# Keys of 55 units turned by VectorE blocks and device memory instead of TensorE

**Profiler page.** One profiled execution on the slowest core, in us unless ns is written; L12 is line 12 of the kernel. 1 busy time (PEld: TensorE's weight loads), 2 busy tenths in 40 slices (PEclk: granted clock), 3 DMA queues, 4 the chain that ended last, 5 costly groups with the idle time before them and its releaser, 6 DMA issues. The chain is left out here.

```text
span 1063.7 us, 18632 instructions
## 1 busy us (share of the span) xinstructions
PE 1029.7 (97%) x5968; PEld 889.7 (84%) x5968; DVE 705.0 (66%) x1428; ACT 531.7 (50%) x1964; POOL 474.7 (45%) x450
## 2 busy tenths in 40 slices
PE   6899999999999999999999999999999999898998
PEld 5798889999899998999989999778777877677877
DVE  6766666767667676676766767754344667889852
ACT  3665455555555555555555545533223445555521
POOL 4544555565554655545455443400013337576511
PEclk9999999999999999999999999999999999999999
DMA  8445666677777767777775554275022156333401
GB/s 289 136 129 157 198 200 191 198 212 201 223 206 215 203 205 222 212 203 228 214 218 166 179 160 148 92 231 145 1 62 63 45 143 159 96 89 90 110 11 40
DMA packets 182134, 167.19 MB, mean 157 GB/s; under 512 B 48337, under 2 KB 133857, under 8 KB 182037
## 3 DMA queue, kind: packets, MB, share of 16 engines
q1 hardware_dynamic: 176676, 148.31, 48.8%
q0 software_dynamic: 4496, 16.91, 5.2%
q10 hardware_dynamic: 864, 0.79, 0.3%
HBM read 103.70 MB, written 49.80 MB: 144 GB/s over the span
## 5 line engine op out<-in xcount | busy, mean ns | idle before, releaser
L829 POOL TENSOR_TENSOR rms<-msq,half_neg 128x4 f32<-128x4 f32 x64 | 79.6, 1243 | 267.4 <-DVE msq L729 267.4
L456 PEld LDWEIGHTS bank<-wqkv,kvT 128*128 128x128 f32 x1536 | 192.4, 191 | 5.1 <-issue 0.5
L436 PE MATMUL bank<-wqkv,kvT 128*128 128x512 f32 x768 | 194.7, 402 | 1.0 <-DVE bank L737 0.6
L456 PE MATMUL bank<-wqkv,kvT 128*128 128x256 f32 x1536 | 194.6, 283 | 0.3 <-issue 0.3
L502 PE MATMUL bank<-wo,aoT 128*128 128x512 f32 x768 | 190.6, 397 | 0.3 <-DVE aoT L671 0.3
L436 PEld LDWEIGHTS bank<-wqkv,kvT 128*128 128x128 f32 x768 | 140.8, 190 | 30.3 <-issue 0.8
L502 PEld LDWEIGHTS bank<-wo,aoT 128*128 128x128 f32 x768 | 139.6, 188 | 26.7 <-DVE aoT L671 0.7
L618 ACT ACTIVATE prob<-bank,nmax 128x128 f32<-128x128 f32 x256 | 90.4, 365 | 51.4 <-DVE nmax L691 51.4
L658 ACT ACTIVATE aoT<-bank 128x512 fp32r<-128x512 f32 x64 | 38.2, 597 | 121.0 <-PE bank L523 121.0
L832 POOL TENSOR_TENSOR pT<-pR,pT 128x512 fp32r<-128x512 f32 x64 | 82.1, 1283 | 15.3 <-ACT pT L607 15.3
L625 ACT ACTIVATE qB<-bank 128x128 f32<-128x128 f32 x256 | 67.3, 278 | 40.6 <-PE bank L436 33.6
(11 more groups left out here) (165 smaller groups left out, 1969.9 us busy)
## 6 DMA issues: line engine op xcount, KB each, us to landing
q_turn<-qB SPq DMA_DIRECT2D x64, 256.0 KB
qT<-q_turn SPq DMA_DIRECT2D x64, 256.0 KB, 3.6
p_turn<-pB SPq DMA_DIRECT2D x64, 256.0 KB, 2.1
pR<-p_turn SPq DMA_DIRECT2D x64, 256.0 KB, 3.3
qS<-qhl SPq DMA_DIRECT2D x32, 256.0 KB, 3.9
wo_raw<-in_L_xattn_Wo_dram SPq DMA_DIRECT2D x30, 256.0 KB, 3.1
wqkv_raw<-in_L_xattn_Wq_dram SPq DMA_DIRECT2D x29, 256.0 KB, 2.9
wload<-w_gu SPq DMA_DIRECT2D x20, 256.0 KB, 3.4
```

Of the source, the lines that this page charges most:

```text
L436: mm = pe.matmul(b_q[:, :], kvT[:, l, kt, p, 1:3, :], wqkv[:, par, r, kt, 0:QW], start=(kt == 0 and n == 0), stop=(kt == KT - 1 and n == 2))
L456: mm = pe.matmul(kv_bank(st, 0)[:, b * 256:(b + 1) * 256], kvT[:, l, kt, p, 2 * b:2 * b + 2, :], wqkv[:, par, r, kt, QW:QKV], start=(kt == ...
L829: pool.tensor_tensor(rms[:, 0:4], msq[:, 0:4], half_neg[:, 0:4], ALU.pow).then_inc(s_rq, 1)
```

**Old kernel.**

| | us |
|---|---|
| median of 3 runs | 1063.4 (1063.34 to 1063.94) |
| the profiled execution, its own time | 1065.54 |
| its span in the profile | 1063.7 |
| PE busy | 1029.7 (97%) |
| DVE busy | 705.0 (66%) |
| ACT busy | 531.7 (50%) |
| POOL busy | 474.7 (45%) |
| one step in the middle of the first stage (304.68 to 314.88, from one store of the probabilities to the next) | 10.20 |
| DMA share from 132 to 480 us | 0.72 |

**Reference program.**

```python
kv = jnp.concatenate([context, latents], axis=1)      # 16 x 128 x 512; latents = layernorm(x)
q = (latents @ Wq)  # 32 heads of 128
k = (kv @ Wk)       # 8 heads of 128
v = (kv @ Wv)
q = rms_norm(q, q_norm_w); k = rms_norm(k, k_norm_w)
qg = q.reshape(bsz, KV_HEADS, groups, q_len, HEAD_DIM)
scores = jnp.einsum('bhgqd,bhkd->bhgqk', qg, k) / np.sqrt(HEAD_DIM)
probs = softmax(scores)
out = jnp.einsum('bhgqk,bhkd->bhgqd', probs, v) ... @ Wo
```

**Patch.** From unit 9 on (`BY_PE = 9`) the keys take the route of the queries: VectorE scales them into PSUM bank 2 and transposes their blocks into `kB`, SyncE's queue stores `kB` to `k_turn` in the same step, and loads it back into `kR` in the next one, behind the probabilities' store and the weights' load; ScalarE copies `kR`, scaled, to `kT`. The first nine units keep TensorE's transposes. ScalarE's sums of squares of the keys write their unused products elsewhere. The pieces of the 4-bit weights are unpacked half a step later, and their loads, stores and gathers move with them. Some semaphores are merged.

```diff
+        BY_PE = 9
+        k_turn = nc.dram_tensor("k_turn", (G, P, 2 * 32), F32).ap()
...
 # SyncE, step
                     blocks_out(sp, p_turn, pB[:, :, :, :]).then_inc(s_p_out, 16)
                 if st.j >= 1:
                     weight_load(st.j - 1)
+                if st.has(1 + BY_PE, UNITS - BY_PE):
+                    sp.wait_ge(s_k_out, st.done(1 + BY_PE, 16))
+                    wait(sp, s_kT, st.done(2))
+                    blocks_back(sp, kR[:, :, :, :], k_turn).then_inc(s_k_back, 16)
                 sp_stores(sp, st.j)
...
                     blocks_back(sp, pR[:, :, :, :], p_turn).then_inc(s_p_back, 16)
+                if st.has(BY_PE, UNITS - BY_PE):
+                    sp.wait_ge(s_kB, st.done(0))
+                    wait(sp, s_k_back, st.done(1 + BY_PE, 16))
+                    blocks_out(sp, k_turn, kB[:, :, :, :]).then_inc(s_k_out, 16)
                 sp_loads(sp, st.j)
...
 # TensorE, step
-            if st.has(1, UNITS):
+            if st.has(1, BY_PE):
                 pe.wait_ge(s_kn, st.done(1))
                 wait(pe, s_kT, st.done(2))
                 for b in range(2):
-                    mm = pe.transpose(turn_bank(st)[:, b * P:(b + 1) * P], kn[:, b, :], ident[:, :])
-                mm.then_inc(s_tk, 1)
+                    mm = pe.transpose(b_kn[:, b * P:(b + 1) * P], plain_keys[:, b, :], ident[:, :])
+                mm.then_inc(s_kB, 1)
...
 # ScalarE, step
             if st.has(0, UNITS):
+                unused = kR[:, :, :, :].rearrange("p e b t -> p (e b t)") if st.j <= BY_PE else b_kn[:, 256:512]
                 act.wait_ge(s_kv, st.done(0))
                 wait(act, s_kms, st.done(1))
+                wait(act, s_kB, st.done(1))
                 for b in range(2):
-                    act.activation(ksq[:, b, :], by_key(kv_bank(st, 0))[:, b, 0:HD], ACT.Square,
+                    act.activation(unused[:, b * HD:(b + 1) * HD], by_key(kv_bank(st, 0))[:, b, 0:HD], ACT.Square,
                                    accum_out=ssq[:, 4 + b:5 + b]).then_inc(s_ksq, 1)
...
                 w_hi(act, 0, (2,))
+            if st.has(1 + BY_PE, UNITS - BY_PE):
+                act.wait_ge(s_k_back, st.done(1 + BY_PE, 16))
+                wait(act, s_s, st.done(2))
+                act.activation(kT[:, :, :].rearrange("p b (a t) -> p a b t", a=G), kR[:, :, :, :], ACT.Copy,
+                               scale=wqk[:, 3:4]).then_inc(s_kT, 1)
...
 # VectorE, step
+            if st.has(BY_PE, UNITS - BY_PE):
+                if st.j == BY_PE:
+                    dve.wait_ge(s_kB, BY_PE)
+                    dve.wait_ge(s_kT, BY_PE)
+                dve.tensor_tensor(b_kn[:, 0:256].rearrange("p (e b d) -> p e b d", e=G, b=2),
+                                  by_key(kv_bank(st, 0))[:, :, 0:HD].rearrange("p b (d e) -> p e b d", e=G),
+                                  rms[:, 4:6].unsqueeze(1).unsqueeze(3).to_broadcast([P, G, 2, 32]),
+                                  ALU.mult).then_inc(s_kn, 1)
+                dve.wait_ge(s_kn, st.done(0))
+                wait(dve, s_k_out, st.done(1 + BY_PE, 16))
+                dve.transpose(kB[:, :, :, :].rearrange("p e b t -> p (e b t)"), b_kn[:, 0:256]).then_inc(s_kB, 1)
...
 # 4-bit weights
         def store_step(c):
-            return done_step(c) + c % 2
+            return done_step(c)
...
-            return FIRST + (3 * c + 2) // 2
+            return FIRST + (3 * c + 3) // 2
...
             if where in ("exp", "rq"):
-                o = 2 * (j - FIRST) + (where == "rq")
+                o = 2 * (j - FIRST) - (where == "exp")
                 if 0 <= o < 3 * CHUNKS:
                     dequant(dve, *divmod(o, 3))
```

More of the change, by code:

```diff
@@ L125, in block_kernel @@
         qB = sb("qB", [P, G, G, 32], F32, s0b)
-        ksq = sb("ksq", [P, 2, HD], F32, s0b)
+        kR = sb("kR", [P, G, 2, 32], F32, s0b)
         pB = sb("pB", [P, G, G, 32], F32, s0b)
-        kn = sb("kn", [P, 2, HD], F32, s0b)
+        kB = sb("kB", [P, G, 2, 32], F32, s0b)
         qT = sb("qT", [P, G, G, 32], F32, s0b)
@@ L239, in block_kernel @@
             sem(f"s_{n}") for n in ("qms", "kms", "qn", "kn", "vlo", "max", "plo", "pn", "aolo", "acc"))
-        s_qB, s_tk, s_pB = sem("s_qB"), sem("s_tk"), sem("s_pB")
-        s_q_out, s_p_out = sem("s_q_out"), sem("s_p_out")
-        s_q_back, s_p_back = sem("s_q_back"), sem("s_p_back")
+        s_qB, s_kB, s_pB = sem("s_qB"), sem("s_kB"), sem("s_pB")
+        s_q_out, s_k_out, s_p_out = sem("s_q_out"), sem("s_k_out"), sem("s_p_out")
+        s_q_back, s_k_back, s_p_back = sem("s_q_back"), sem("s_k_back"), sem("s_p_back")
         s_rq, s_rk = sem("s_rq"), sem("s_rk")
@@ L246, in block_kernel @@
         b_kv = (bank[3], bank[1])
-        b_n = bank[5]
+        b_n, b_kn = bank[5], bank[2]
+        BY_PE = 9
         q_turn = nc.dram_tensor("q_turn", (G, P, P), F32).ap()
+        k_turn = nc.dram_tensor("k_turn", (G, P, 2 * 32), F32).ap()
         p_turn = nc.dram_tensor("p_turn", (G, P, P), F32).ap()
+        plain_keys = kB[:, :, :, :].rearrange("p e b t -> p (e b t)").rearrange("p (b d) -> p b d", b=2)
         STEPS0 = UNITS + 4
-        def turn_bank(st):
-            return bank[2] if st.j < UNITS else b_q
         def unit(st, lag):
@@ L416, in pe_first @@
         def pe_first(pe):
-            pe.wait_ge(s_const, 4)
+            pe.wait_ge(s_const, 7)
             pe_tokens(pe, 0)
@@ L505, in pe_step0 @@
             if st.j == UNITS:
-                pe.wait_ge(s_kn, UNITS - 1)
+                pe.wait_ge(s_kB, UNITS)
                 pe.wait_ge(s_vlo, UNITS - 1)
@@ L633, in act_step0 @@
                 x2_hi(act, 1)
-            if st.has(1, UNITS):
-                act.wait_ge(s_tk, st.done(1))
+            if st.has(1, BY_PE):
+                act.wait_ge(s_kB, st.done(1))
                 if st.j == 1:
                     act.wait_ge(s_idx_n, 2)
-                act.activation(kT[:, :, :], turn_bank(st)[:, 0:256].rearrange("p (b k) -> p b k", b=2), ACT.Copy,
+                act.activation(kT[:, :, :], b_kn[:, 0:256].rearrange("p (b k) -> p b k", b=2), ACT.Copy,
                                scale=wqk[:, 3:4]).then_inc(s_kT, 1)
             if st.has(0, UNITS):
+                unused = kR[:, :, :, :].rearrange("p e b t -> p (e b t)") if st.j <= BY_PE else b_kn[:, 256:512]
                 act.wait_ge(s_kv, st.done(0))
                 wait(act, s_kms, st.done(1))
+                wait(act, s_kB, st.done(1))
                 for b in range(2):
-                    act.activation(ksq[:, b, :], by_key(kv_bank(st, 0))[:, b, 0:HD], ACT.Square,
+                    act.activation(unused[:, b * HD:(b + 1) * HD], by_key(kv_bank(st, 0))[:, b, 0:HD], ACT.Square,
                                    accum_out=ssq[:, 4 + b:5 + b]).then_inc(s_ksq, 1)
@@ L747, in dve_step0 @@
                 dve.wait_ge(s_rk, st.done(0))
-                wait(dve, s_tk, st.done(1))
-                dve.tensor_tensor(kn[:, :, :], by_key(kv_bank(st, 0))[:, :, 0:HD],
+            if st.has(0, BY_PE):
+                wait(dve, s_kB, st.done(1))
+                dve.tensor_tensor(plain_keys[:, :, :], by_key(kv_bank(st, 0))[:, :, 0:HD],
                                   rms[:, 4:6].unsqueeze(2).to_broadcast([P, 2, HD]), ALU.mult).then_inc(s_kn, 1)
+            if st.has(BY_PE, UNITS - BY_PE):
[9 more added lines that the diff above has]
+                dve.transpose(kB[:, :, :, :].rearrange("p e b t -> p (e b t)"), b_kn[:, 0:256]).then_inc(s_kB, 1)
             if st.j in BEHIND:
@@ L858, in ln_apply @@
                               ALU.subtract, ALU.mult).then_inc(s_xn, 1)
-        s_blank = sem("s_blank")
         s_param, s_zi = sem("s_param"), sem("s_zi")
@@ L945, in sp_tables @@
         def sp_tables(sp, kinds):
-            sp.wait_ge(s_blank, 2)
+            sp.wait_ge(s_const, 6)
             for k in kinds:
@@ L1015, in sp_loads @@
                 quantized_load(sp, 0)
+            if j == FIRST:
                 quantized_load(sp, 1)
@@ L1058, in gather_row @@
             for c in range(CHUNKS):
-                if j != (FIRST - 1 if c < 2 else done_step(c - 2)):
+                if j != (FIRST - 1 + c if c < 2 else done_step(c - 2)):
                     continue
@@ L1264, in dve_between @@
             if j == TABLES + 2 and where == "end":
-                dve.wait_ge(s_blank, 3)
+                dve.wait_ge(s_const, 6)
                 dve.tensor_scalar(shift[:, :], pid[:, :], 7, 2, ALU.bitwise_and, ALU.logical_shift_left).then_inc(s_idx_n, 1)
@@ L1385, in block_kernel @@
         s_cx, s_kq = sems("s_cx", 2), sems("s_kq", 2)
-        (s_bn3, s_st3, s_rs3, s_xn3, s_cR, s_cRl, s_qR, s_qRl, s_th) = (
-            sem(f"s_{n}") for n in ("bn3", "st3", "rs3", "xn3", "cR", "cRl", "qR", "qRl", "th"))
+        (s_st3, s_rs3, s_xn3, s_cR, s_cRl, s_qR, s_qRl, s_th) = (
+            sem(f"s_{n}") for n in ("st3", "rs3", "xn3", "cR", "cRl", "qR", "qRl", "th"))
         s_ct_out, s_ct_in = sem("s_ct_out"), sems("s_ct_in", 2)
```

(10 more changed lines are left out.)

**Predicted.** It took TensorE to set the pace, in steps of 10.20 us: 7.2 us saved on transposes turn 1063.4 into 1056.2, and 4 us given back by late key loads lead to 1060.0 us, range 1055.5 to 1067.5.

**After the run.** The kernel now needs 1.0% more time.

| | before | after |
|---|---|---|
| median, us | 1063.67 (1063.34 to 1064.17, 4 runs) | 1073.61 (1072.66 to 1075.78, 4 runs) |
| the profiled execution, its own time | 1065.54 | 1072.66 |
| its span | 1063.7 | 1070.8 |
| PE busy in 132 to 480 us | 348.00 | 337.78 |
| DMA share in 132 to 480 us | 0.72 | 0.80 |

The ratio is 1.0103, with a 95% interval from 1.0087 to 1.0118: the change costs about 10 us. The two profiled executions differ by less, 7.1 us, as that of before took 1.9 us more than its median and that of after 0.9 us less.

What follows compares the result with a forecast made beforehand.

Steps and rivals of the forecast that it cites:

- the right mechanism for the loss: Query/key/value-piece steps: keys' load behind three issues lands after scores want it, up to 0.5 us late, not caught up.
- what TensorE saves: From unit 9 on, two key transposes fewer per unit: 55 x 0.13 = 7.2 us taken away.
- how late the load is: 21 query/key/value-piece steps: up to 0.5 us late; half the bytes, so about 0.2 us lost each, 4 us.
- the other steps: Steps with an output-projection piece: keys' load goes out about 1 us after the store, in time; no loss.
- the 4-bit pieces half a step later: Dequantization moved half a step later: put at nothing, as off TensorE's path.
- The strongest way to the other side: Load takes 3.3 us or more: 21 x 0.5 = 10.5 us lost, 1066.7 us; slower by over 0.2% given 0.29.

Runs made afterwards that it cites:

- the keys' load in the middle: Changed kernel with the keys' load issued between the probabilities' store and the weights' load: 1066.70 us, ratio 1.0040.

**Why the prediction was wrong.**

The forecast was 1060.0 us, from 1055.5 to 1067.5, and the changed kernel took 1073.6 us. The prediction had the right mechanism for the loss, but mis-sized two of its terms (what TensorE saves and how late the load is), took two at nothing without a look (the other steps and the last one) and put a gain at nothing (the 4-bit pieces half a step later).

**The main cause.** The keys' load is issued behind the weights' load and lands after the scores want it. In the changed kernel the scores of one unit, the store of the probabilities, the keys' load, its copy and the scores of the next unit form a ring, and nothing in it can be made up for later: no step behind unit 10 is shorter than 9.99 us. In the 20 steps of units 11 to 62 with a query/key/value piece its parts are on average: 5.06 us from the scores to the probabilities' store, 1.92 us from there to the issue of the keys' load (three weight issues stand between), 3.10 us until the copy starts, 0.61 us from the copy to the scores, together 10.69 us. TensorE's own work in a step takes 9.99 us. In all 20 the scores start 0.61 us behind the start of the copy, with nothing to spare. VectorE's added work is not on the ring: the 5.06 us from the scores to the store were 5.13 in the same steps before. With the load moved ahead of the weights the kernel took 1066.7 instead of 1073.6 us (ratios to before 1.0040 and 1.0103): the store is then followed by the keys' load after 0.75 us, the copy starts 2.48 us behind the load's issue, and in 17 of the 20 steps the keys are in time (profile of its fastest execution, 1063.9 us). With the keys by TensorE again the kernel took 1060.6 us (0.9971), which makes the route of the keys a loss of 14 us. The traffic by itself is not what did it: with the keys by TensorE and their store and load issued for nothing, the kernel took 1061.9 us, at the same DMA share.

**What TensorE saves: right in kind, too small.** The forecast took 0.13 us a step for the two transposes, 7.2 us in all. A step without them takes 9.99 instead of 10.20 us. From the start of the keys' projection to that of the output projection it is 3.01 us before (303.29 to 306.30) and 2.88 after (301.32 to 304.20), the 0.13 us of the forecast; the other 0.08 us are in the output projection, which is 2.82 us ahead of the next product before (306.30 to 309.12) and 2.74 after (304.20 to 306.94). Over the 54 steps to units 10 to 63 this comes to 11.3 us.

**How late the load is: the step that failed.** The forecast worked out 0.5 us late from the probabilities' load (3.3 us to landing), and then took 0.2 us, "since the load carries half the bytes", 4 us given back over 21 steps. Those 0.2 us are the step that failed. The traces show 10.68 - 9.99 = 0.69 us in 20 of them on average, and 0.3 in the 21st (the step to unit 11): 14 us. The load did land 0.2 us sooner, 3.10 us from issue to copy instead of 3.3, so that part of the step was nearly right. But the forecast let this one gain take away most of the 0.5 us and held everything else on the ring to be as computed, and all of it went the other way: the load was issued 1.92 us behind the store, not 1.8; the scores started 0.61 us behind the copy's start, not 0.48; and TensorE was ready 9.99 us after the last scores, not 10.07. The place in the queue counted for more than the size: in the same execution the load took 3.10 us behind 384 KB of weights, 2.97 us in the steps with 256 KB, and 2.4 to 2.6 us in the last six, with no weights ahead, where the DMA share was lower too (0.53 from 632 to 680 us, against 0.81 from 160 to 560). Moved ahead of the weights it landed in 2.4 us in the median. Rows of 1 KB instead of pieces of 256 B took 2.97 us behind the 384 KB. The Trainium skill ("DMA: Bandwidth & Descriptors", section "Anatomy of one DMA — SWDGE (gpsimd) path") gives a DMA a fixed cost of about 2.0 us, whatever its size, on another path than this queue's; the shortest landings here, 2.0 us for the keys' store of 128 KB and 2.0 us for the probabilities' store of 256 KB, agree. A forecast that kept the landing time of the nearest transfer would have said the 0.5 us that it had worked out.

**Steps held to be in time.** The forecast gave the other steps no loss. Five of 32 were late (10.27 to 11.33 us), and the 32 average 10.12 us, 32 x 0.13 = 4 us over 9.99. In three of the five the keys' load was held until the keys' own store had landed, 6.8 to 7.1 us after its issue; in one the keys' load took 3.8 us. The longest shows the same wait as the run with the load moved up: the probabilities were ready at 469.53, and their store had to wait for the probabilities' load before it, which took 7.9 us.

```profile
463.47 0.36 SPq L382 DMA_DIRECT2D pR<-p_turn  x1
...
468.81 0.72 DVE L732 STREAM_TRANSPOSE pB<-bank 128x512 f32<-128x512 f32 x1
...
471.40 0.63 ACT L616 ACTIVATE pT<-pR 128x512 fp32r<-128x512 f32 x1 [1.89 <-DMA pR<-p_turn]
...
471.44 0.33 SPq L378 DMA_DIRECT2D p_turn<-pB  x1
```

What made these transfers slow was not shown; in four of the five steps the load of a 4-bit piece went out just behind the slow transfer, but other steps with such a load were in time (that at 214.36 us).

**The last step was not looked at.** The scores of unit 64 start 10.96 us after those of unit 63, where it was 6.67 us: no projections of a new unit stand between them, and the keys' load waits behind the last but one store of probabilities, which goes out 7.4 us after the scores, as it did before (7.5 us), and not 5.1 as in the middle. The timeline of TensorE of the changed kernel shows the wait:

```profile
674.66 0.98 PE L532 MATMUL bank<-pT,vv 128*128 128x256 f32 x6 [0.19 <-POOL pT L860]
679.96 2.05 PE L475 MATMUL bank<-kT,qT 128*128 128x128 f32 x8 [4.32 <-issue]
```

With the keys' load first in SyncE's step this step took 6.70 us.

**The 4-bit pieces half a step later: put at nothing, and a gain.** With the keys by TensorE and the rest of the change kept, the kernel took 1060.6 us, 0.3% less than before on the same chip. Before, VectorE stood 4.4 us at the first 4-bit piece, and that went through to TensorE as a wait of 2.3 us, and the steps to units 9 and 10 took 13.42 and 10.97 us instead of 10.20. The merged semaphores came with it and were not told apart. The forecast called this traffic "off TensorE's path" without looking at the one step where it starts.

**The strongest way to the other side** was this mechanism, with 0.5 us in 21 steps and 1066.7 us. It fell 7 us short: the steps were later (0.69 us), others were late too, and the last step came on top, against larger gains than it had counted.

**The sum of the profiled executions.** TensorE's savings -11.3; the 21 steps with a query/key/value piece +14.1; the other steps +4.3; the last step +4.3; the 4-bit pieces -4.0; start and end of the kernel -0.2. That is 7.2 us, and their spans differ by 7.1.

**What to carry to other kernels.**

When work leaves the engine that sets the pace for a route with a store and a load, write down the whole ring from one unit to the next, with the issues that stand ahead of the load, and compare it with the step; here a ring that was 0.7 us longer than the step in 20 of 53 steps cost 14 us, more than the 11.3 us of work that was taken away. Even with the keys' load moved up and read as rows of 1 KB, with the blocks' re-arrangement left out, the kernel took 1063.7 us, no less than before, while the rest of the change without the route took 1060.6. Then look at the places where the pipeline is thin, the first and the last steps: there a latency that the middle hides is paid in full. The Trainium skill ("DMA: Bandwidth & Descriptors", section "Rules for kernel authors") says to issue a DMA early and wait for it late; the run with the keys' load moved up by 1.2 us in the steps with three weight issues (1066.7 against 1073.6 us) agrees, and the run with it first of all (1067.0 us) shows the limit: on a queue whose program waits in order, an early load that needs a store of its own holds up what stands behind it.

**What the runs showed of the hardware.**

- Two 128x128 transposes of float32 between long groups of matmuls cost 0.13 us in their own place and 0.08 us more in the group behind them, where their busy time says 0.38 us.
- A load of 128 KB in 512 pieces of 256 B lands in 2.4 us in the median (2.3 to 2.9) when it stands ahead of other loads, and 128 rows of 1 KB in 2.3 us (2.1 to 4.0). The number of pieces hardly shows in the load's own landing. It shows in the whole, 1066.7 against 1063.7 us (ratios to before 1.0040 and 0.9998), with five long steps instead of ten in the profiled executions.
- Single transfers land far later than their median, at either DMA share: the probabilities' load took up to 7.0 us (median 3.3) before, at 0.72, and up to 8.5 us (median 3.8) at 0.81 with the keys' load in the middle. Late landings alone need not cost: with the keys by TensorE and the same traffic the probabilities' load took up to 7.8 us at 0.81, and only one of 53 steps was long (1061.9 us).
